# Sparse attention: the flag, the order of blocks and scores, and two of the counts

### What does this kernel compute?

```python
scores = jnp.einsum('bhnd,bhmd->bhnm', q, k) / jnp.sqrt(jnp.float32(hd))
k_value = max(1, int(N * SPARSITY))
threshold = jax.lax.top_k(scores, k_value)[0][..., -1:]
scores = jnp.where(scores < threshold, jnp.float32(-1000000000.0), scores)
attn = jax.nn.softmax(scores, axis=-1)
out = jnp.einsum('bhnm,bhmd->bhnd', attn, v)
...
x = x + _L0_attn_ref(_layernorm(x, axis=-1), ...)
x = x + _L0_ffn_ref(_layernorm(x, axis=-1), ...)
```

### Which lines change?

GpSimd no longer waits for the flag: it writes its coefficients and distances at once, and in the rare branch VectorE waits for the first four distances and then writes the coefficients and these four again (`measure_again`). The 16 blocks go half by half (eight tiles of one half of the rows, then of the other) in place of tile by tile, each has a product of its own behind it, the ring of exponents grows from four to eight, and the scores stand between the first six blocks. VectorE stores the first two tiles of scores before it looks at the flag. ScalarE's first count covers six tiles (FA), and VectorE counts the other two; the exponents are spread anew over the counts, and the product is copied out in the next iteration.

```diff
-        PRING = 4
+        PRING = 8
...
+        FA = 6
+        CNT = 2 * T + FA
...
                 if do_c:
-                    pool.wait_ge(exact, k)
-                    pool.sem_inc(passed_pool, 1)
+
                     nc.gpsimd.tensor_scalar(below[:, :], e5[:, :], 0.0, None, ALU.is_lt)
...
                     pool.wait_ge(counted, after_first(k))
+                    pool.wait_ge(counted_dve, (T - FA) * (k + 2))
                     pool.sem_inc(passed_pool, 1)
+
+                    nc.gpsimd.tensor_scalar(acc[0][:, FA:T], above[:, FA:T], 2.0, -float(N), ALU.mult, ALU.add)
+                    pool.drain()
...
                 for t in range(T):
                     if do_b:
                         second(t)
-                    if do_d and t >= 4:
-                        exponent(t - 4)
-                for t in range(T):
+                    if do_e and t == 1:
+                        copy_product()
+                    if do_d and t >= FA:
+                        exponent(t - FA)
+                for t in range(FA):
                     if do_a:
                         first(t)
-                    if do_d and t >= 1 and t < 7:
-                        exponent(t + 3)
+                    if do_d:
+                        exponent(T - FA + t)
                 for t in range(T):
                     if do_b:
                         third(t)
-                    if do_d and t < 6:
-                        exponent(t + 10)
-                    if do_d and t == 6:
-                        copy_product()
+                    if do_d:
+                        exponent(T + t)
...
+                def measure_again():
...
+                    for t in range(YRING):
+                        nc.vector.tensor_scalar(Y[t][:, :], zo[:, t, :], y_scale[:, t:t + 1], y_bias[:, t:t + 1],
+                                                ALU.mult, ALU.add)
+                    dve.drain()
...
+                if do_a:
+                    for t in range(2):
+                        evacuate(t)
                 if do_c:
                     dve.wait_ge(miss_ready, k)
                     reduce_flag().then_inc(flag_ready, 1)
                 if do_d:
                     for t in range(4, T):
                         drop(t)
-                if do_a:
-                    for t in range(2):
-                        evacuate(t)
                 if do_c:
...
                     with dve.If(dve.snap(bad) > 0):
 
+
+                        dve.wait_ge(sel_ready, k)
+                        dve.wait_ge(y_ready, T * (k - 1) + YRING)
...
-                    dve.drain().then_inc(exact, 1)
+                        measure_again()
...
+                def first(t):
...
+                    nc.vector.tensor_scalar(marks[:, :], zn[:, t, :], guess[:, t:t + 1], None, ALU.is_gt,
+                                            ALU.add, accum_out=above[:, t:t + 1]).then_inc(counted_dve, 1)
...
-                    t, nh = j // NB, j % NB
+                    t, nh = j % T, j // T
...
-                    if j < NB:
+                    if t == 0:
                         pe.wait_ge(m_ready, T * g + T // NB * (nh + 1))
...
-                if do_d:
-                    for j in range(DB):
+
+                for j in range(BLK + DB):
+                    if do_d and j < BLK:
                         distance(j)
-
-                for j in range(DB, BLK + DB):
-                    if do_a and j - DB < T - 2:
-                        scores(2 + j - DB)
-                    if do_d:
-                        if j < BLK:
-                            distance(j)
-                        if j >= DB + 1 and (j - DB) % NB == 1:
-                            products((j - DB) // NB)
+                    if do_a and j in (1, 2):
+                        scores(j + 1)
+                    if do_a and j == 2:
+                        scores(4)
+                    if do_a and DB <= j < DB + 3:
+                        scores(5 + j - DB)
+                    if do_d and j >= DB:
+                        product(j - DB)
```

More of the change, by code:

```diff
@@ L601, in attend @@
         acc = [sb(f"acc{r}", [P, T]) for r in range(3)]
+        above, guess = sb("above", [P, T]), sb("guess", [P, T])
+        marks = sb("marks", [P, N], BF16)
         move, square, far = sb("move", [P, T]), sb("square", [P, T]), sb("far", [P, T])
@@ L651, in attend @@
         counted = sem("counted")
+        counted_dve = sem("counted_dve")
         p0_ready = sem("p0_ready")
@@ L658, in attend @@
         flag_ready = sem("flag_ready")
-        exact = sem("exact")
         y_ready = sem("y_ready")
@@ L677, in attend @@
         BLK = NB * T
-        PAIRS = T
-        CNT = 3 * T
+        FA = 6
+        CNT = 2 * T + FA
         UNROLL = 30
@@ L711, in after_second @@
         def after_second(k):
-            return CNT * k + 2 * T
+            return CNT * k + FA + T
         def after_first(k):
-            return T if isinstance(k, int) and k < 0 else CNT * k + 3 * T
+            return FA if isinstance(k, int) and k < 0 else CNT * k + 2 * FA + T
         def after_third(k):
-            return CNT * k + (3 if isinstance(k, int) and k == GROUPS - 1 else 4) * T
+            return CNT * k + (FA if isinstance(k, int) and k == GROUPS - 1 else 2 * FA) + 2 * T
         @block.sync
@@ L754, in iteration @@
                     if steady or k - 3 >= 0:
-                        sp.wait_ge(pv_done, PAIRS * (k - 2))
+                        sp.wait_ge(pv_done, BLK * (k - 2))
                     load_d(k - 1, 1 - par)
@@ L825, in iteration @@
                     nc.gpsimd.tensor_scalar(tneg[old][:, :], shift_in[old][:, :], -1.0, None, ALU.mult)
+                    nc.gpsimd.tensor_scalar(guess[:, :], shift_in[old][:, :], 1.0, None, ALU.mult)
                     nc.gpsimd.tensor_scalar(hstep[old][:, :], shift_in[old][:, :], 0.5 * SPACING, None, ALU.mult)
@@ L952, in first @@
                     act.wait_ge(evac_done, T * (k + 1) + t + 1)
-                    sign(0, t, zn, tneg[old], after_first(k) - T + t)
+                    sign(0, t, zn, tneg[old], after_first(k) - FA + t)
                 def second(t):
@@ L967, in exponent @@
                     if steady or k > 2 or j >= PRING:
-                        act.wait_ge(pv_done, PAIRS * g + (j - PRING) // 2 + 1)
+                        act.wait_ge(pv_done, BLK * g + j - PRING + 1)
                     nc.scalar.activation(PR[j % PRING][:, :], ps_d[j % DB][:, :], ACT.Exp,
@@ L972, in copy_product @@
                 def copy_product():
[L973 to L976, removed]
+                    act.wait_ge(pv_done, BLK * g)
+                    if steady or k >= 5:
+                        act.wait_ge(at_stored[old], turn(k, par, -5, 16 * NB) + 16 * NB)
+                    nc.scalar.copy(oT[old][:, :], ps_m[:, :]).then_inc(copied, 1)
                 for t in range(T):
@@ L1101, in search @@
                     load_flag()
+                def measure_again():
+                    nc.vector.tensor_scalar(below[:, :], e5[:, :], 0.0, None, ALU.is_lt)
+                    nc.vector.tensor_scalar(inc[:, :], p[:, :], ULP, None, ALU.mult)
+                    dve.drain()
+                    nc.vector.tensor_tensor(inc[:, :], inc[:, :], below[:, :], ALU.mult)
+                    nc.vector.tensor_scalar(unscale[:, :], below[:, :], -2 * SMALL, SMALL, ALU.mult, ALU.add)
+                    nc.vector.tensor_scalar(y_scale[:, :], below[:, :], 2 * SMALL, -SMALL, ALU.mult, ALU.add)
+                    nc.vector.tensor_scalar(side[:, :], below[:, :], -2.0, 1.0, ALU.mult, ALU.add)
+                    dve.drain()
+                    nc.vector.tensor_tensor(tref[:, :], p[:, :], inc[:, :], ALU.add)
+                    nc.vector.tensor_tensor(place[:, :], side[:, :], e5[:, :], ALU.mult)
+                    dve.drain()
+                    nc.vector.tensor_tensor(y_bias[:, :], unscale[:, :], tref[:, :], ALU.mult)
+                    nc.vector.tensor_scalar(place[:, :], place[:, :], -0.5, None, ALU.add)
+                    dve.drain()
+                    nc.vector.tensor_scalar(unscale[:, :], below[:, :], 2.0 / SMALL, -1.0 / SMALL, ALU.mult, ALU.add)
+                    for t in range(YRING):
+                        nc.vector.tensor_scalar(Y[t][:, :], zo[:, t, :], y_scale[:, t:t + 1], y_bias[:, t:t + 1],
+                                                ALU.mult, ALU.add)
+                    dve.drain()
                 def drop(t):
@@ L1111, in evacuate @@
                     dve.wait_ge(s_done, T * (k + 1) + t + 1)
+                    if do_d:
+                        dve.wait_ge(m_ready, T * (k - 2) + t + 1)
                     if t == 0:
@@ L1154, in iteration @@
                     with dve.If(dve.snap(bad) > 0):
+                        dve.wait_ge(sel_ready, k)
+                        dve.wait_ge(y_ready, T * (k - 1) + YRING)
+                        dve.sem_inc(passed_dve, 1)
                         dve.drain()
@@ L1184, in iteration @@
```

(24 more changed lines are left out.)

### What does the profiler show before the change?

How to read it: one execution, slowest core, us unless ns; L and a number is a source line. 1 busy time by engine, 2 the same in 40 slices (tenths; PEclk the granted TensorE clock), 3 DMA queues, 4 the chain that set the end, 5 groups by cost and what they waited for, 6 DMA issues and landing times. The chain is left out here.

```text
span 6446.0 us, 105175 instructions
## 1 busy us (share of the span) xinstructions
PE 4869.0 (76%) x24652; PEld 2261.9 (35%) x24652; DVE 4913.0 (76%) x8051; ACT 5027.7 (78%) x8882; POOL 3435.0 (53%) x6900
## 2 busy tenths in 40 slices
PE   7876676777777777777777777677777777767888
PEld 4443222333332332323333333233333333325665
DVE  6674877888887888878888888788788788755665
ACT  3434988999998998989999999899999899852333
POOL 2222655666665655656666666566666566542221
PEclk9888888988888888888888889888888898878899
DMA  4342111111111111111111111111111111113332
GB/s 147 141 164 97 49 42 46 48 49 50 51 50 41 49 51 41 50 43 49 50 49 51 50 48 48 47 48 48 48 51 50 42 51 50 41 38 110 113 115 76
DMA packets 398148, 400.03 MB, mean 62 GB/s; under 512 B 206320, under 2 KB 273904, under 8 KB 397296
## 3 DMA queue, kind: packets, MB, share of 16 engines
q1 hardware_dynamic: 397296, 391.50, 19.4%
HBM read 288.36 MB, written 102.24 MB: 61 GB/s over the span
## 5 line engine op out<-in xcount | busy, mean ns | idle before, releaser
L946 ACT ACTIVATE sign_out<-Z,tneg 128x1024 bf16<-128x1024 f32 x3072 | 3510.0, 1144 | 189.4 <-DVE Z L1117 163.5
L1117 DVE TENSOR_SCALAR_CACHE_REDUCE Z<-ps_s,shift_in 128x1024 f32<-128x1024 f32 x1024 | 1299.4, 1280 | 602.7 <-PE ps_s L1235 559.5
L806 POOL TENSOR_SCALAR Y<-Z,y_scale,y_bias 128x1024 f32<-128x1024 f32 x1024 | 1398.7, 1373 | 221.7 <-issue 180.1
L969 ACT ACTIVATE PR<-ps_d 128x512 f32<-128x512 f32 x2048 | 1211.7, 592 | 357.5 <-PE ps_m L1268 202.3
L1252 PE MATMUL ps_d<-qa,ka 128*128 128x512 bf16 x2048 | 873.5, 427 | 759.3 <-DVE M L1107 624.1
L1268 PE MATMUL ps_m<-PR,v_in 128*64 128x512 f32 x4096 | 1160.7, 646 | 347.5 <-ACT PR L969 347.5
L1128 DVE MAX8 cand<-Y 128x8 f32<-128x1024 f32 x1024 | 1234.5, 1215 | 0.0
L1233 PE MATMUL ps_s<-ka,qa 128*128 128x512 bf16 x2048 | 885.3, 432 | 204.8 <-DVE Z L1117 158.6
L1123 DVE TENSOR_SCALAR Y<-Y 128x1024 int32<-128x1024 int32 x1024 | 776.6, 758 | 191.1 <-POOL Y L806 191.1
L1257 PEld LDWEIGHTS ps_d<-identb,M 128*128 128x128 bf16 x8192 | 705.3, 107 | 599.8 <-issue 203.7
L1257 PE MATMUL ps_d<-identb,M 128*128 128x128 bf16 x8192 | 881.5, 236 | 0.0
(11 more groups left out here) (173 smaller groups left out, 5377.3 us busy)
## 6 DMA issues: line engine op xcount, KB each, us to landing
qa<-q_parts SPq DMA_DIRECT2D x512, 128.0 KB
ka<-k_parts SPq DMA_DIRECT2D x256, 128.0 KB
ka<-k_parts SPq DMA_DIRECT2D x512, 64.0 KB
qb<-q_parts SPq DMA_DIRECT2D x256, 128.0 KB
kb<-k_parts SPq DMA_DIRECT2D x512, 64.0 KB
q_parts<-p_qp SPq DMA_DIRECT2D x16, 1536.0 KB, 5.2
k_parts<-p_kp SPq DMA_DIRECT2D x16, 1536.0 KB, 5.2
att<-oT SPq DMA_DIRECT2D x256, 66.0 KB
```

The costliest lines, as they stand in the source:

```text
L806: nc.gpsimd.tensor_scalar(Y[t % YRING][:, :], zo[:, t, :], y_scale[:, t:t + 1], y_bias[:, t:t + 1], ALU.mult, ALU.add).then_inc(y_ready, 1)
L946: nc.scalar.activation(sign_out[t % 2][:, :], source[:, t, :], ACT.Sign, bias=at[:, t:t + 1], scale=BELOW, accum_out=acc[r][:, t:t + 1]).t ...
L969: nc.scalar.activation(PR[j % PRING][:, :], ps_d[j % DB][:, :], ACT.Exp, scale=SCALE).then_inc(exp_done, 1)
L1117: nc.vector.tensor_scalar(zn[:, t, :], ps_s[t % 2][:, :], shift_in[old][:, t:t + 1], None, ALU.add, ALU.max, accum_out=top[:, t:t + 1]).th ...
```

### How fast was the old version?

| | before |
|---|---|
| median of three runs | 6,451.36 us (6,448.54 to 6,454.37) |
| the profiled execution: time, span | 6,447.76 us, 6,446.0 us |
| TensorE busy (matmul) | 4,869.0 us, 76% |
| VectorE busy | 4,913.0 us, 76% |
| ScalarE busy | 5,027.7 us, 78% |
| GpSimd busy | 3,435.0 us, 53% |
| granted TensorE clock, mean | 0.874 |

### What was predicted before the run?

The prediction took the bound to pass from ScalarE and VectorE to VectorE: 35.0 + 0.5 + 2 = 37.5 us per head instead of 40, 320 us less over 128 heads, so 6,130 us, range 5,990 to 6,310.

### Faster or slower?

Slower: a run takes 8.5% more time than it did.

The changed kernel takes 7,006.07 us (median of four runs, 6,992.41 to 7,008.94) against 6,451.59 us: 1.0855 times as long, 95% interval 1.0837 to 1.0874. The profiled execution has a span of 7,007.2 us. That is 555 us more.

What follows compares the result with a forecast made beforehand.

Steps and rivals of the forecast that it cites:

- ScalarE loses 2.3 us per head: On ScalarE, two of the 24 sign counts go, 2.3 us per head, leaving about 33.9 of 36.2 us.
- The bound passes to VectorE: Mid-kernel, VectorE's 32.4 us per head plus 2.6 us for two counts gives 35.0 us, above ScalarE's 33.9.
- 0.5 us for the rare branch: Per-head share of an estimated 8 us per rare visit, with six visits in 100 heads.
- 2 us of waits: VectorE's wait for scores per head, expected to shrink from 4.2 us with scores going early between blocks.
- The sum: VectorE's time per head: 35.0 work + 0.5 rare branch + 2 waits = 37.5 us instead of 40.
- GpSimd's distances run ahead: GpSimd's 6.8 us wait for the flag goes; its eight distances run ahead of VectorE, which need not wait.
- The rare branch costs 8 us more per visit: In the rare branch, a visit also waits for GpSimd's first four distances and repeats them, estimated at 8 us.
- The strongest way to slower: VectorE keeps all its waits; 2.6 us and the longer branch add 400 us, about 6,850 us; chance of slower 0.07.
- The forecast of 2.5 us per head: The whole change's expected gain per head mid-kernel: 37.5 us instead of 40, 320 us less over 128 heads.

### Why was the prediction wrong?

The forecast was 6,130 us, and 7,006 us were measured, against 6,452 us before the change.

The main cause of the loss is one move in VectorE's order: the first two tiles of scores are stored ahead of the flag instead of behind the second half of the mask. With this move alone undone, and all else of the change left in, the kernel took 6,446.84 us, against 7,006.07 us with it and 6,451.59 us before the change. From the flag to the first instruction behind the jump over the rare branch, VectorE needs 5 to 6 us in every one of these kernels (medians of the ordinary heads); only what has been issued ahead of the jump runs in that time. The two stores had been such work, at no cost: with four mask tiles they filled 5.1 of the 5.4 us of before. Ahead of the flag they cost their 2.4 us and 1.1 us of waiting for the first scores, since TensorE is then still at the last products of the head before. From the mask's start to the store of tile 2 takes 12.7 us instead of 9.8 with the move undone. TensorE cannot go on before that store, stood still for 6.6 us in the head that was read (7.3 us on average over 90 heads), and worked at half the clock for 2.6 us afterwards. An ordinary head takes 42.5 us with the move and 37.8 without.

Step by step:

- *ScalarE loses 2.3 us per head.* Right: 27.4 us of signs per head became 25.1. But ScalarE then waits 8.2 us per head for blocks (739.9 us in 90.25 heads), so nothing of it reached the end.
- *The bound passes to VectorE: 35.0 us of work per head, 0.5 us for the rare branch, 2 us of waits.* This is the step that failed, and it failed at the waits. From 1,500 to 5,500 us VectorE of the changed kernel works for 36.4 us per head and is idle for 8.0 us. The wait ahead of the stored scores was to shrink from 4.2 to 2 us, because scores go early between the blocks. It grew to 6.0 us (4.1 us for scores, 1.9 us behind the jump). I counted the move of the two stores as nothing, since it adds no work. VectorE's timeline of before should have warned: the jump over the rare branch lies between the flag and the store of tile 2, and these two stores run under it. The sum also left out, without a reason, VectorE's other idle time: 3.4 us of 7.6 us per head before the change. With the stores put back, work (35.1 us) and wait for scores (1.5 us) came out about as forecast, but 3.3 us of other idle time were still there, and together they are 39.9 us per head in that stretch, as before. That the sum of work does not set the end of the changed kernel is shown by taking the two counts off VectorE again: 2.5 us of counts per head less, and 38 us of 7,006.
- *GpSimd's distances run ahead, and VectorE need not wait for them.* The wait went (1.3 us per head before the change, none after), but the distances slow the mask, which the sum had at nothing: 6.9 us per head in place of 5.5. The Trainium skill, "SBUF — State Buffer", section "Who interferes with whom", says that GpSimd shuts out a VectorE instruction in a two-port mode, and the other way round, for a whole instruction. The trace agrees so far as four mask tiles took 4.23 us under two distances that took 3.33 us, where they take 2.73 and 2.39 us apart (in the kernel with the stores put back). With GpSimd's wait put back the mask was fast again, and the ordinary head took 42.5 us all the same: the collision lies under the jump and is not the cause.
- *The rare branch costs 8 us more per visit, an estimate given without its working.* Right mechanism, too small: 58.3 us became 70.4, 12.1 us. The distances that are waited for and written again account for 9.9 us of it, by the kernel with GpSimd's wait put back, which has 60.5. With eight visits this is 79 us.
- *The strongest way to slower, 6,850 us, by scores that stand behind blocks waiting for exponents.* The size was near, the mechanism was another. In-order TensorE did take part: a product by itself takes 1.07 us, and two on the two column halves take 1.08 together, as they did before the change. Pairing them in the changed kernel on two halves gave 6,705 us, on one half 6,811 us. This length is in the loop, but it became a loss only together with the move: with the products left single and the stores put back, the kernel was as fast as before the change.
- *What the rest of the change is worth.* With the move undone, ordinary heads gain 0.9 us each (38.7 to 37.8, 102 us in 119), and the rare ones give back 8 x 11.8 = 94 us: a ratio of 0.9994, interval 0.9985 to 1.0004. The forecast of 2.5 us per head was too high for this part too, by the idle time that the sum left out.

How the 4.7 us of an ordinary head divide between the later flag, the lower clock and the chain behind them was read from the traces only (2.8 us up to the store of tile 2, and about 2 us from there to the next mask, by means); no run took the clock alone. The granted clock does not order the kernels by time: its mean was 0.874 before, 0.899 in the changed kernel, 0.948 with the stores put back, and 0.857 with pairs on two halves, which took 301 us less than the changed kernel. Pairs on two halves together with the stores put back were not tried.

### What carries over to other kernels?

A data-dependent jump has a latency that runs beside whatever was issued ahead of it: see which instructions fill it before moving any, for a move that adds no work can still uncover it. When two in-order engines hand tiles to each other, count the loop from hand-over to hand-over; adding up each engine's busy time gave a bound here that neither of them reached, and taking 2.5 us of work per head off VectorE outside the loop brought 38 us of 7,006. When a sum of work becomes a forecast of time, every part of the engine's idle time needs a line of its own: here 3.4 us per head had none.

### What did the runs show of the hardware?

In the changed kernel's head that was read, four loads of a register from on-chip memory took 0.31 to 0.53 us each, and the store behind the jump started 4.1 us after it (3.3 us in a head of the kernel with the stores put back; the medians are 3.6 and 3.0 us). Why the jump takes so long was not isolated. The Trainium skill, "Runtime: NRT & Kernel Launch", section "Instruction fetch mechanics", says that a taken branch to a target outside the pages on hand has to fetch them first; the trace is in keeping with that, as the queue for instructions moved four packets between 3,017 and 3,026 us, three of them between the jump and the store behind it. From 1,500 to 5,500 us such a packet starts 0.5 to 2 us behind this jump in 86 of 91 heads. But no run here moved the target nearer.

Sending the second product of each pair to the other half of the columns, with nothing else changed, was worth 106 us. Putting products side by side in the same half was worth 195 us: a pair takes 1.86 us from its start to the next block, where two single products take 2.00, which is 0.8 us per head of the 1.6 us won in an ordinary head; the rest was not isolated.
